# One-hot columns of a table pick, made and signalled in three parts instead of one

**Trace summary.** The page is one execution under the profiler, slowest core; times in us unless marked ns, Lnnn a source line. Parts: engine busy times, 40 slices in busy tenths (PEclk is TensorE's granted clock), DMA queues, the critical chain, the costliest instruction groups (busy, mean ns, idle before and its releaser), DMA issues.

```text
span 3075.5 us, 69459 instructions
## 1 busy us (share of the span) xinstructions
PE 2348.7 (76%) x21314; PEld 1764.1 (57%) x21314; DVE 1975.6 (64%) x3274; ACT 1050.3 (34%) x1549; POOL 1643.5 (53%) x1539
## 2 busy tenths in 40 slices
PE   3666596477868896888688868886888688868867
PEld 2333242375746675667566756675667566766745
DVE  6999416643675568556855685568556855685635
ACT  1333005214234433443344424442443244424223
POOL 0000002377656766675666666756776667665771
PEclk9878797678989998999899989998999899989979
DMA  4100110212211221122112211221122212221110
GB/s 108 41 27 27 45 55 1 68 46 50 90 38 41 51 89 41 42 51 89 41 43 49 89 44 40 51 80 45 45 50 71 62 43 49 60 69 38 47 47 17
DMA packets 81279, 159.89 MB, mean 52 GB/s; under 512 B 41663, under 2 KB 46189, under 8 KB 78685
## 3 DMA queue, kind: packets, MB, share of 16 engines
q0 software_dynamic: 49056, 99.65, 13.1%
q1 hardware_dynamic: 22592, 50.90, 4.7%
q10 hardware_dynamic: 9134, 3.81, 0.7%
HBM read 122.80 MB, written 31.46 MB: 50 GB/s over the span
## 4 chain that ended last, share of the span: by engine, by line
PE 55%; DVE 17%; issue 14%; ACT 8%; POOL 2%; POOLq 2%; DMA 1%; DVEq 1%; ACTq 0%; SPq 0%
PE psum L667 14%; PE psum L684 13%; PE psum L561 8%; PE psum L545 5%; PE psum L507 4%; PE psum L648 3%; ACT arena L868 2%; POOL arena L422 2%; PE psum L532 2%; ACT L868 2%; PE psum L570 2%; ACT L864 1%; ACT arena L873 1%; PE psum L533 1%; PE psum L526 1%
## 5 line engine op out<-in xcount | busy, mean ns | idle before, releaser
L422 POOL DMA_INDIRECT arena<-corner_table,arena x1519 | 1622.8, 1068 | 895.0 <-issue 582.7
L1360 DVE TENSOR_TENSOR arena<-arena 128x1152 f32<-128x1152 f32 x448 | 582.3, 1354 | 146.1 <-POOLq L407 98.6
L667 PE MATMUL psum<-ident,arena 128*128 128x128 f32 x4608 | 585.2, 282 | 67.2 <-DVE arena L1360 65.6
L684 PE MATMUL psum<-arena 128*128 128x128 f16 x9216 | 549.5, 223 | 62.0 <-issue 53.7
L684 PEld LDWEIGHTS psum<-arena 128*128 128x128 f16 x9216 | 542.0, 99 | 72.0 <-issue 71.3
L667 PEld LDWEIGHTS psum<-ident,arena 128*128 128x128 f32 x4608 | 526.7, 147 | 89.8 <-issue 89.6
L868 ACT ACTIVATE arena<-psum,biasT,w1scale 128x512 f32<-128x512 f32 x512 | 357.5, 779 | 39.7 <-PE psum L545 37.8
L912 ACT ACTIVATE arena<-psum 128x384 f16<-128x384 f32 x192 | 94.1, 490 | 800.8 <-PE psum L637 788.5
L545 PE MATMUL psum<-XT,w_high 128*128 128x512 f16 x512 | 207.9, 406 | 124.3 <-ACT arena L868 103.7
L561 PE MATMUL psum<-arena,w 128*64 128x512 f32 x1024 | 275.0, 662 | 0.0
L395 POOL MEMSET arena<- 128x16128 f32 x1 | 13.5, 13540 | 477.5 <-DVE scaling L1415 477.5
(11 more groups left out here) (224 smaller groups left out, 2931.6 us busy)
## 6 DMA issues: line engine op xcount, KB each, us to landing
corner_table<-arena SPq DMA_DIRECT2D x64, 448.0 KB
arena<-corner_table,arena POOLq DMA_INDIRECT x1519, 3.0
arena<-c_dft SPq DMA_DIRECT2D x16, 1024.0 KB, 4.8
arena<-L_ffn_W ACTq DMA_DIRECT2D x4, 512.0 KB
out_dram<-X SPq DMA_DIRECT2D x8, 256.0 KB, 4.1
w<-L_ffn_W ACTq DMA_DIRECT2D x2, 512.0 KB
arena<-c_taps SPq DMA_DIRECT2D x1, 392.0 KB
wout<-L_conv_out_w ACTq DMA_DIRECT2D x4, 64.0 KB
```

The costliest lines, as they stand in the source:

```text
L422: pool.indirect_dma_start(out=ring[:, slot, k, :], out_offset=None, in_=table_rows_of[parity], in_offset=bass.IndirectOffsetOnAxis(ap=ista ...
L667: mm = nc.tensor.matmul(P_TA[g // 4][:, g % 4 * P:(g % 4 + 1) * P], prod[:, slot, k, :], ident[:, :], start=(k == 0), stop=(k == K - 1), i ...
L684: mm = nc.tensor.matmul(P_PICK[p][:, k * P:(k + 1) * P], onehot[:, i, p * PCOLS + k * P:p * PCOLS + (k + 1) * P], tab16[:, part, g, i, :], ...
L1360: V.tensor_tensor(prod[:, slot].rearrange("p k (q c) -> p (k q) c", q=4), ring[:, place].rearrange("p k (q c) -> p (k q) c", q=4), weights ...
```

**Old kernel.**

- median of 3 runs: 3078.51 us (3077.75 to 3079.79)
- profiled execution, its own time: 3077.29 us
- its span in the trace: 3075.5 us
- TensorE matmul (PE) busy: 2348.7 us, 76%
- VectorE (DVE) busy: 1975.6 us, 64%
- GpSimd (POOL) busy: 1643.5 us, 53%
- ScalarE (ACT) busy: 1050.3 us, 34%
- mean granted clock of TensorE: 0.896
- chain that ended last: PE 55%, DVE 17%, issue 14%, ACT 8%

**Computes.**

```python
def gather(yi, xi):
    valid = ((yi >= 0) & (yi < h_) & (xi >= 0) & (xi < w_)).astype(v.dtype)
    yc = jnp.clip(yi, 0, h_ - 1).astype(jnp.int32)
    xc = jnp.clip(xi, 0, w_ - 1).astype(jnp.int32)
    return v[bidx, yc, xc, gidx] * valid[..., None]
samp = gather(y0, x0) * (wy0 * wx0)[..., None] + gather(y0, x0 + 1) * (wy0 * wx1)[..., None] \
     + gather(y0 + 1, x0) * (wy1 * wx0)[..., None] + gather(y0 + 1, x0 + 1) * (wy1 * wx1)[..., None]
return jnp.einsum('bhwgkc,bhwgk->bhwgc', samp, weights)
...
out = _dcn_sample(v, deform, weights).reshape(b_, h_, w_, G * C)
return out @ out_w + out_b
```

**Change tried.** The one-hot columns of a tile are made in three parts of 384 columns: VectorE waits for one part of the rows, makes its columns for all 8 blocks of pixels (24 instructions in place of 8), and signals each part. TensorE waits, ahead of each part of the pick, for that part's signal. ScalarE, before it overwrites a part of the rows, waits for the columns of that part of the tile before.

```diff
-                                if p == 0:
-                                    wait_alone(pe, x_onehot, x + 1)
+                                wait_alone(pe, x_onehot, PARTS * x + p + 1)
                                 wait_alone(pe, x_weighted, PARTS * x + p + 1)
...
             def rows_of(x, p):
                 act.wait_ge(x_rows, PARTS * x + p + 1)
                 if not isinstance(x, int) or x:
-                    wait_alone(act, x_onehot, x)
+                    wait_alone(act, x_onehot, PARTS * (x - 1) + p + 1)
                 nc.scalar.activation(rows16[:, p], P_ROWS, ACT.Copy).then_inc(x_rowscp, 1)
...
             def one_hot(x):
 
-                wait_alone(dve, x_rowscp, PARTS * (x + 1))
-                for i in range(T):
-                    done = V.tensor_scalar(onehot[:, i, :], rows16.rearrange("p a n -> p (a n)"), pixel[:, i:i + 1], None,
-                                           ALU.is_equal)
-                done.then_inc(x_onehot, 1)
+                for p in range(PARTS):
+                    wait_alone(dve, x_rowscp, PARTS * x + p + 1)
+                    for i in range(T):
+                        done = V.tensor_scalar(onehot[:, i, p * PCOLS:(p + 1) * PCOLS], rows16[:, p], pixel[:, i:i + 1], None,
+                                               ALU.is_equal)
+                    done.then_inc(x_onehot, 1)
```

**Estimate beforehand.** It took a VectorE-TensorE loop to set the time inside a pair of tiles. Plain pairs change by about 0, norm pairs lose 2.8 + 1.2 us per image, 28 us over seven images: 3104 us forecast, range 3080 to 3116.

**After the run.** The kernel now needs 1.9% more time.

The changed kernel takes 3137.12 us (median of 4 runs, 3132.6 to 3144.12) against 3078.26 us before: slower, ratio 1.0192 with a 95% interval of 1.0172 to 1.0212. The profiled execution took 3135.37 us, its span is 3133.6 us, and the mean granted clock of TensorE is 0.879 (0.896 before).

A forecast was written before the change was run, and what follows sets the result against it.

The forecast's parts named there:

- Sixteen more compares cost 2.0 us of VectorE per tile: VectorE's one-hot columns: 24 compares instead of 8, the extra sixteen at 0.21 - 0.086 us each, about 2.0 us per tile.
- The picks of the second tile start about 1.5 us sooner: Second tile of a pair: first third of columns ready after some 1.9 us, so nearly all TensorE's 1.51 us wait goes.
- The end of the pair gives this back: VectorE finishes all columns before adding the pair's last output; slack 0.59 us, so -1.5 + 2.0 - 0.6, about 0, without norms.
- 1.3 + 2.0 - 0.6: Pair with the sample norm: products pushed back 1.3 us, 2.0 us more columns, 0.6 us slack; end forecast 2.8 us later.
- The 1.2: Pair with the token norm: VectorE's wait is 1.45 us, and the pair's end was forecast to move by about 1.2 us.
- Seven images lose 28 us in all: Whole kernel: one image loses 2.8 + 1.2, about 4 us, in its norm pairs; seven images lose 28 us.
- The rival that the parts inside the pair cause the loss: Follow-up rival: inside parts delay VectorE's stage copies and GpSimd's gathers 2 us; phases stay some 33 us longer, about 3082 us.

**Why the forecast had the direction and missed the size.**

In what follows a pair is two tiles interpolated one after the other, the gap is TensorE's idle time from the end of a pair's last project to the next work, and a phase is that next work, experts or samples, up to the next pair. Sums are over 27 of the 32 pairs, all but the first two and the last three.

The main cause: the longer row of compares at the end of each pair holds back an output that TensorE waits for, and TensorE then loses twice, by the wait and by the lower clock that follows it. With the parts made only inside the pairs, and whole columns at their ends, the kernel took 3068.81 us where the full change took 3137.12 and the old kernel 3078.26. With the change kept and the new gap filled with unread matmuls it took 3092.89. Of the 40.8 us between the traces of these last two, 38.7 lie in the phases, while the gaps stayed as long. So the lower clock behind the gap makes up the 32.9 us by which the phases had grown, over half of the 59; the filling went 5.8 us beyond that, below the old kernel's phases, so not all of its 44 us are the change's loss.

- **Sixteen more compares cost 2.0 us of VectorE per tile.** Right: 24 took 5.59 us in the median where 8 took 3.52, which is 2.07 us more. A third of the columns still costs 316 of 515 ns; from these two means some 0.22 us of each compare is fixed, an estimate, where 0.21 had been put down. The Trainium skill ("VectorE: DVE Perf Modes", the section on the TRN2 errata) says that such operations run over their specification by a fixed cost per instruction and not by a factor. As to a fixed part the trace agrees: a third of the columns takes 61% of the time.
- **The picks of the second tile start about 1.5 us sooner.** Right: 43.6 us in 27 pairs, 1.6 each.
- **The end of the pair gives this back.** Right in kind. First tile, second tile and gap together moved by -0.1 us in a pair with nothing between its tiles (0 forecast), by +2.5 in the pair whose second tile also holds the sample norm (2.8, though 1.3 + 2.0 - 0.6 make 2.7) and by +0.2 in that with the token norm (1.2). The 1.2 does not follow from the one wait of 1.45 us that it was read from, since 2.0 - 1.45 + 2.0 - 0.6 is 1.95, and VectorE had a second wait in that pair, of 0.76 us ahead of its next product. The two together are longer than the 2.0 us, and the second tile there took no longer than before (20.9 us, 21.1 before). Over the 27 pairs the sum is +17.3 us; 28 had been forecast for seven images.
- **Seven images lose 28 us in all: the prediction counted only the pairs and put the phases between them at nothing, without a reason.** This step failed. The phases grew by 32.9 us. After 1.99 us of idle time TensorE's granted clock fell to the lower level: the experts' 128x512 matmuls took 0.64 us instead of 0.38, with a clock of 0.50 in a 2 us window behind the gap. The time at the lower clock, in the gap and the 6 us behind it, rose from 19.8 to 115.5 us. With unread matmuls in the gap it was 9.4 us, the gap as long as without them, and the phases 5.8 us shorter than in the old kernel. The Trainium skill ("TensorE: Matmul & The Clock Gate", the section on HAM oscillation) tells the same pattern: a wait between bursts lets the array fall back to the lower clock, and the next burst starts cold. In its example the wait is one for a DMA and longer than this one; here 1.99 us behind VectorE was followed by 0.64 us for a matmul that takes 0.38.
- **The first and the last pairs were put at nothing too.** Also missed: the two first and three last pairs took 14.1 us longer, with GpSimd's gathers still to come in; one wait of VectorE for a gather there was 11.45 us, and 3.91 in the kernel before. In the traces with parts at one place only, these pairs moved by 1 us or less. Why it needs both was not tried.

Without the phases the two spans would differ by 25.2 us, and the forecast was 25.5 above the old time. That agreement is luck: the pairs lost 17.3 us where 28 had been put down, and the rest lies in the first and the last pairs and ahead of them.

The rival that the parts inside the pair cause the loss, since they delay VectorE's later work and GpSimd's gathers, fell: with those alone the kernel is 0.3% faster than before (ratio 0.997, 0.9959 to 0.9981).

One thing stays open. With parts only inside the pairs the phases also grew by 23.3 us, with the gaps unchanged. Their lower clock came late, behind idle stretches that all these kernels have. One of them, at the same place of a phase on TensorE's timelines, first in the kernel before:

```profile
1679.36 0.39 PE L545 MATMUL psum<-XT,w_high 128*128 128x512 f16 x1 [2.58 <-ACT arena L868]
```

then in the kernel with parts only inside the pairs:

```profile
1672.01 0.61 PE L545 MATMUL psum<-XT,w_high 128*128 128x512 f16 x1 [2.58 <-ACT arena L867]
```

The same wait of 2.58 us is followed by full speed in one and by 0.61 us in the other. The 27 phases hold 26 such waits of about 2.6 us; the first matmul behind them was slow (over 0.45 us) after 4 in the kernel before, after 9 in the kernel with parts only inside the pairs and after 3 in the full change. What decides it no run isolated. That kernel's own executions differ in the same way: 3063.36 us at a mean clock of 0.889 and 3075.66 us at 0.884.

**What to carry to other kernels.**

Before splitting an operation to signal sooner, multiply what each new instruction adds (0.13 us here, some 0.22 fixed less the 0.09 by which neighbours overlap) by their number and follow that sum to the next thing the same engine owes, not only to the consumer that gets its part early: here the parts inside the pair alone gained 10 us, and the kernel lost 59 because the same code also ran ahead of an output that TensorE waited for. A wait of TensorE is priced with what its clock does afterwards; here gaps of 2 to 3 us, where they had been under 1, came with phases that were longer by 0.4 to 2.6 us in the mean, by the kind of pair. The phases behind a change are to be compared matmul by matmul: the experts' matmuls, which the diff doesn't touch, took 436 ns in the mean where they had taken 406, and that gave the missing half away.

**What the runs showed that was not expected.**

With the full change, about 2 us of idle time at the end of a pair was followed by a fall of the granted clock at all 13 places ahead of the experts, and seven unread 128x512 matmuls (1.67 us) ahead of the wait kept it up at all 13: work that computes nothing made the changed kernel 44 us faster. The length of the idle time does not decide it alone: with the parts only at the pair's end the gap at these places was as long or longer, 1.90 to 2.28 us, and the clock fell at 2 of the 13. And the phases can grow by tens of microseconds with the gaps ahead of them unchanged: by 23.3 us in the kernel with parts only inside the pairs.
